# Score product behind the forward product, row sums on ScalarE, even fold among the gathered sums, backward product at the third base chunk

## What was changed

- The 8-column score product (`mean`) moves from the end of TensorE's step to right behind the forward product of the next; the maximum, exponential and reciprocal of the scores move with it, on VectorE behind the second and third gathered sum, on ScalarE behind the square.
- The row sums `xsum` are no longer a reduction on VectorE: ScalarE copies `xT` in eight pieces of 128 columns, each with an accumulated sum, and signals after each four; VectorE subtracts in two halves.
- On VectorE the even fold moves from behind the second statistics to between the scaling of the hidden rows and their low part; `fo` has one buffer in place of two. The statistics of the channel three ahead come first in the step.
- On ScalarE the copies `xn`, `fh` and `osb` come earlier in the step.
- TensorE's backward product comes after two base chunks instead of four (`BACK_AT`).
- The up weights get a staging tile of their own and are loaded and split once ahead of the loop.

```diff
@@ -822,10 +821,10 @@
                         .then_inc(S["fold_odd1"], 1)
 
                     upto(pool, "fold_odd1", r, u, 3)
-                    upto(pool, "fold_lo", r, u, 1)
+                    upto(pool, "fold_lo", r, u, 2)
                     lo, hi = odd[:, 1:Q + 1], odd[:, HALF - 1:Q - 1:-1]
-                    G.tensor_tensor(fo[:, a, 2], lo, hi, ALU.subtract).then_inc(S["fold_odd"], 1)
-                    G.tensor_tensor(fo[:, a, 3], lo, hi, ALU.add).then_inc(S["fold_odd"], 1)
+                    G.tensor_tensor(fo[:, 2], lo, hi, ALU.subtract).then_inc(S["fold_odd"], 1)
+                    G.tensor_tensor(fo[:, 3], lo, hi, ALU.add).then_inc(S["fold_odd"], 1)
                 if has(r, u, 1):
                     upto(pool, "stats2", r, u, 1)
                     G.tensor_tensor(n2[:, 0:1], c2[:, 0:1], mhalf[:, :], ALU.pow).then_inc(S["rstd2"], 1)
@@ -849,6 +848,18 @@
         def _(act):
             A = nc.scalar.activation
             def step(r, u):
+                if has(r, u, 3):
+                    a = (u + 3) % 2
+                    upto(act, "norm1", r, u, 3)
+
+                    upto(act, "fold_even", r, u, 2)
+                    upto(act, "fold_odd1", r, u, 2)
+                    A(xn[:, :], kt[:, a], ACT.Identity, scale=n1[:, a, 0:1], bias=n1[:, a, 1:2]).then_inc(S["xn_ready"], 1)
+                if has(r, u, 2):
+
+                    upto(act, "p_ready", r, u, 1)
+                    upto(act, "f_done", r, u, 2)
+                    A(sq[:, :, :], fe[:, :, :], ACT.Square, scale=1.0 / 32).then_inc(S["sq_done"], 1)
                 if has(r, u, 0):
 
                     upto(act, "smax_done", r, u, 0)
@@ -856,18 +867,6 @@
                       accum_out=soft[:, 2:3]).then_inc(S["sexp_done"], 1)
                 if has(r, u, 2):
 
-                    upto(act, "p_ready", r, u, 1)
-                    upto(act, "f_done", r, u, 2)
-                    A(sq[:, :, :], fe[:, :, :], ACT.Square, scale=1.0 / 32).then_inc(S["sq_done"], 1)
-                if has(r, u, 3):
-                    a = (u + 3) % 2
-                    upto(act, "norm1", r, u, 3)
-
-                    upto(act, "fold_even", r, u, 2)
-                    upto(act, "fold_odd1", r, u, 2)
-                    A(xn[:, :], kt[:, a], ACT.Identity, scale=n1[:, a, 0:1], bias=n1[:, a, 1:2]).then_inc(S["xn_ready"], 1)
-                if has(r, u, 2):
-
                     upto(act, "p_turned", r, u, 1, 16)
                     upto(act, "p_ready", r, u, 2)
                     A(ph[:, 0], pw[:, :], ACT.Copy).then_inc(S["p_hi"], 1)
@@ -876,10 +875,27 @@
                     upto(act, "h_turned", r, u, -1, 16)
                     upto(act, "hs_ready", r, u, 0)
                     A(hh[:, 0], hs[:, :], ACT.Copy).then_inc(S["h_hi"], 1)
+                if has(r, u, 3):
+                    a = (u + 3) % 2
+
+                    upto(act, "fold_turned", r, u, 2, 16)
+                    upto(act, "fold_odd", r, u, 3, 2)
+                    upto(act, "even_folded", r, u, 3)
+                    A(fh[:, 0], fo[:, :, :].rearrange("p a b -> p (a b)"), ACT.Copy).then_inc(S["fold_hi"], 1)
+                if has(r, u, 2):
+                    upto(act, "corr_done", r, u, 1)
+                    upto(act, "i_done", r, u, 2)
+                    A(osb[:, :], fe[:, 1, 0:M], ACT.Copy).then_inc(S["o_copied"], 1)
                 if at(r, u, -3):
 
                     act.wait_ge(down_loaded, 16)
                     A(d16[:, 0], down_st, ACT.Copy, scale=scale[:, 1:2]).then_inc(down_hi, 1)
+                if at(r, u, -2):
+
+                    act.wait_ge(half_loaded, 32)
+                    A(w16[:, 0, WH:IC], half[:, :, :], ACT.Copy, scale=scale[:, 0:1]).then_inc(w_hi, 1)
+                    act.wait_ge(up_loaded, 16)
+                    A(u16[:, 0], up_st[:, :, :], ACT.Copy, scale=scale[:, 2:3]).then_inc(up_hi, 1)
                 if has(r, u, 1):
 
                     upto(act, "norm2", r, u, 1)
...
@@ -887,35 +903,20 @@
                     t = (u + 1) % 2
                     A(x2n[:, :], x2[:, t], ACT.Identity, scale=n2[:, 0:1], bias=n2[:, 1:2]).then_inc(S["x2n_ready"], 1)
                 if has(r, u, 2):
-                    upto(act, "corr_done", r, u, 1)
-                    upto(act, "i_done", r, u, 2)
-                    A(osb[:, :], fe[:, 1, 0:M], ACT.Copy).then_inc(S["o_copied"], 1)
-                if at(r, u, -2):
-
-                    act.wait_ge(half_loaded, 32)
-                    A(w16[:, 0, WH:IC], half[:, :, :], ACT.Copy, scale=scale[:, 0:1]).then_inc(w_hi, 1)
-                if has(r, u, 3):
-                    a = (u + 3) % 2
-
-                    upto(act, "fold_turned", r, u, 2, 16)
-                    upto(act, "fold_odd", r, u, 3, 2)
-                    upto(act, "even_folded", r, u, 3)
-                    A(fh[:, 0], fo[:, a].rearrange("p a b -> p (a b)"), ACT.Copy).then_inc(S["fold_hi"], 1)
-                if has(r, u, 2):
 
                     upto(act, "vals_ready", r, u, 2)
                     A(e6[:, :], val[:, :], ACT.Exp, bias=nv0[:, :], accum_out=wsum[:, :]).then_inc(S["wexp_done"], 1)
-                if at(r, u, -1):
-
-                    act.wait_ge(half_loaded, 48)
-                    A(u16[:, 0], half[:, :, :], ACT.Copy, scale=scale[:, 2:3]).then_inc(up_hi, 1)
                 if has(r, u, 1):
                     t = (u + 1) % 2
 
                     upto(act, "base_done", r, u, -1)
                     upto(act, "t3_done", r, u, 1)
-                    A(xT[:, t, 0].rearrange("p c h -> p (c h)"), tr[:, :, :].rearrange("p a b -> p (a b)"), ACT.Copy)\
-                        .then_inc(S["xT_hi"], 1)
+                    upto(act, "sc_ready", r, u, 0)
+                    for b in range(2):
+                        for c in range(4 * b, 4 * b + 4):
+                            last = A(xT[:, t, 0, c], tr[:, b, (c % 4) * P:(c % 4 + 1) * P], ACT.Copy,
+                                     accum_out=xsum[:, c:c + 1])
+                        last.then_inc(S["xT_hi"], 1)
                 if has(r, u, 2):
                     t = u % 2
 
...
@@ -963,33 +964,35 @@
                             .then_inc(S["x2_ready"], 1)
 
             def step(r, u):
-                if has(r, u, 0):
-
-                    upto(dve, "mean_done", r, u, 0)
-                    V.tensor_reduce(soft[:, 0:1], mean[:, :], axis=AX, op=ALU.max)
-                    dve.drain()
-                    ts(soft[:, 1:2], soft[:, 0:1], -SCORE).then_inc(S["smax_done"], 1)
+                if has(r, u, 3):
+                    a = (u + 3) % 2
+                    dma_upto(dve, k_loaded, r, u, 3)
+                    stats(kt[:, a], st, mv, c1[:, a], "stats1")
                 if has(r, u, -1):
 
                     upto(dve, "acc_done", r, u, -1)
                     t = (u - 1) % 2
                     stt(x2[:, t], acc[:, :, :].rearrange("p a b -> p (a b)"), scale[:, 3:4], x2[:, t],
                         ALU.mult, ALU.add).then_inc(S["out_ready"], 1)
-                if has(r, u, 3):
-                    a = (u + 3) % 2
-                    dma_upto(dve, k_loaded, r, u, 3)
-                    stats(kt[:, a], st, mv, c1[:, a], "stats1")
+                if has(r, u, 1):
+                    upto(dve, "acc0_done", r, u, 1)
+                    gather_sum(r, u, (0, 1))
+                if has(r, u, 0):
+
+                    upto(dve, "mean_done", r, u, 0)
+                    V.tensor_reduce(soft[:, 0:1], mean[:, :], axis=AX, op=ALU.max)
+                    dve.drain()
+                    ts(soft[:, 1:2], soft[:, 0:1], -SCORE).then_inc(S["smax_done"], 1)
+                if has(r, u, 1):
+                    gather_sum(r, u, (2,))
                 if has(r, u, 0):
                     upto(dve, "sexp_done", r, u, 0)
                     V.reciprocal(soft[:, 3:4], soft[:, 2:3])
-                if has(r, u, 1):
-                    upto(dve, "acc0_done", r, u, 1)
-                    gather_sum(r, u, (0, 1))
                 if has(r, u, 2):
                     upto(dve, "p_hi", r, u, 2)
                     V.tensor_tensor(ph[:, 1], pw[:, :], ph[:, 0], ALU.subtract).then_inc(S["p_lo"], 1)
                 if has(r, u, 1):
-                    gather_sum(r, u, (2,))
+                    gather_sum(r, u, (3,))
                 if has(r, u, 0):
                     dve.drain()
                     upto(dve, "h_hi", r, u, -1)
@@ -997,16 +1000,6 @@
                     stt(hs[:, :].rearrange("p (e r) -> p e r", e=E), hps[:, :].rearrange("p (e r) -> p e r", e=E),
                         soft[:, 3:4], ex8[:, :].unsqueeze(2).broadcast_to([P, E, R]), ALU.mult, ALU.mult)\
                         .then_inc(S["hs_ready"], 1)
-                if has(r, u, 1):
-                    gather_sum(r, u, (3,))
-                if has(r, u, 0):
-                    dve.drain()
-                    upto(dve, "h_hi", r, u, 0)
-                    V.tensor_tensor(hh[:, 1], hs[:, :], hh[:, 0], ALU.subtract).then_inc(S["h_lo"], 1)
```

(140 more changed lines are left out.)

## The program it belongs to

```python
h = tok(log_dt, Lambda, x, 1024)                       # (64, 128, 1024)
# autocorrelation layer, on xh = layernorm(h)
f = rfft(xh); corr = irfft(f * conj(f))
weights, delay = top_k(corr, 6)
h = h + sum over the 6 of roll(xh, -delay) * softmax(weights)
# dense layer, on x = layernorm(h)
base = einsum('bsi,oi->bso', x, W_org)
q = einsum('bi,ki->bk', x.mean(axis=1), Wq)
coeffs = softmax(einsum('bk,ek->be', q, lora_keys) / sqrt(128))
hl = einsum('bsi,eir->bser', x, lora_down)
h = h + base + einsum('be,bser,ero->bso', coeffs, hl, lora_up)
```

## Baseline

| what | before |
|---|---|
| time, median of 3 runs (lowest to highest) | 2292.51 us (2289.16 to 2299.26) |
| profiled execution, time / span | 2293.98 us / 2292.2 us |
| TensorE busy | 1905.3 us, 83% |
| VectorE busy | 1836.8 us, 80% |
| GpSimd busy | 888.5 us, 39% |
| ScalarE busy | 797.8 us, 35% |
| share of the chain that ended last: DMA gathers `gb` | 24% |
| the same: DVE work / DVE's own queue | 24% / 20% |

### One profiled run, no edit

One profiled execution on the slowest core, in us unless ns is written; L12 is line 12 of the kernel. 1 busy time (PEld: TensorE's weight loads), 2 busy tenths in 40 slices (PEclk: granted clock), 3 DMA queues, 4 the chain that ended last, 5 costly groups with the idle time before them and its releaser, 6 DMA issues.

```text
span 2292.2 us, 31253 instructions
## 1 busy us (share of the span) xinstructions
PE 1905.3 (83%) x9620; PEld 1054.2 (46%) x9620; DVE 1836.8 (80%) x3523; ACT 797.8 (35%) x1435; POOL 888.5 (39%) x913
## 2 busy tenths in 40 slices
PE   0467426999988989999998999999998999999898
PEld 0455313444444444444444444444444444445444
DVE  8999647888888788888887888887888788888874
ACT  6799623222323222322323232222223232232221
POOL 3000033444444434444444444433444444444431
PEclk9998757999999999999999999999999999999999
DMA  5377765666666666666666666666766666666762
GB/s 205 108 222 224 226 204 163 203 205 214 220 204 212 203 198 201 205 208 217 220 210 206 216 200 203 199 202 211 220 210 206 214 198 199 197 211 212 220 184 83
DMA packets 388359, 461.92 MB, mean 202 GB/s; under 512 B 280560, under 2 KB 280944, under 8 KB 388208
## 3 DMA queue, kind: packets, MB, share of 16 engines
q1 hardware_dynamic: 342256, 293.86, 43.9%
q0 software_dynamic: 46080, 167.79, 20.6%
HBM read 260.25 MB, written 134.22 MB: 172 GB/s over the span
## 4 chain that ended last, share of the span: by engine, by line
DMA 25%; DVE 24%; DVEq 20%; issue 9%; POOLq 3%; POOL 3%; PE 2%; ACT 2%; ACTq 0%; SPq 0%
DMA gb<-k_twice,idx 24%; DVEq L959 8%; DVE part_sum L958 5%; DVEq L1008 5%; DVE ph L990 3%; POOLq L842 3%; POOL gb L844 3%; DVE hs L997 2%; DVE m L1032 2%; DVE st L941 2%; DVE evn L1013 2%; DVEq L1036 2%; DVEq L943 2%; DVE cb L1029 1%; DVE fo L1019 1%
## 5 line engine op out<-in xcount | busy, mean ns | idle before, releaser
L1113 PE MATMUL acc<-w,xT 128*128 128x512 f16 x3072 | 683.6, 379 | 0.0
L958 DVE SCALAR_TENSOR_TENSOR part_sum<-gb,wfac,part_sum 128x1024 f32<-128x1024 f32 x256 | 397.2, 1552 | 128.9 <-DMA gb<-k_twice,idx 128.1
L1113 PEld LDWEIGHTS acc<-w,xT 128*128 128x128 f16 x3072 | 300.1, 98 | 349.8
L844 POOL DMA_INDIRECT gb<-k_twice,idx x320 | 307.9, 962 | 154.2 <-issue 154.2
L1106 PE MATMUL hps<-d,xT 128*128 128x512 f16 x1536 | 345.9, 382 | 0.0
L1121 PE MATMUL acc<-u,hT 128*128 128x512 f16 x1536 | 342.2, 379 | 3.6 <-DMA hT<-hh 3.4
L1130 PE MATMUL fe<-fwd,foT 128*128 128x256 f16 x1536 | 262.0, 349 | 63.9 <-DMA foT<-fh 62.8
L1130 PEld LDWEIGHTS fe<-fwd,foT 128*128 128x128 f16 x1536 | 185.7, 124 | 124.5 <-issue 53.7
L1106 PEld LDWEIGHTS hps<-d,xT 128*128 128x128 f16 x1536 | 152.6, 99 | 172.2 <-issue 4.9
L1121 PEld LDWEIGHTS acc<-u,hT 128*128 128x128 f16 x1536 | 148.6, 98 | 174.8 <-DMA hT<-hh 7.7
L841 POOL TENSOR_TENSOR idx<-lag,rowbase 128x5 uint32<-128x5 uint32 x64 | 78.8, 1231 | 371.5 <-DVEq L1051 371.5
(11 more groups left out here) (180 smaller groups left out, 2587.6 us busy)
## 6 DMA issues: line engine op xcount, KB each, us to landing
k_twice<-kt SPq DMA_DIRECT2D x128, 512.0 KB, 3.8
k_rows<-kst SPq DMA_DIRECT2D x64, 512.0 KB, 6.3
kt<-k_rows SPq DMA_DIRECT2D x64, 512.0 KB, 8.3
kb<-k_rows SPq DMA_DIRECT2D x64, 512.0 KB, 6.7
out<-x SPq DMA_DIRECT2D x64, 512.0 KB, 8.1
gb<-k_twice,idx POOLq DMA_INDIRECT x320, 10.0
wa<-in_w_re SPq DMA_DIRECT2D x16, 256.0 KB, 2.8
wb<-in_w_im SPq DMA_DIRECT2D x16, 256.0 KB, 3.0
```

The source lines that it names most:

```text
L844: G.indirect_dma_start(gb[:, s], None, twice[u % 2], bass.IndirectOffsetOnAxis(ap=idx[:, s:s + 1], axis=0)).then_inc(gathered[s], 16)
L958: stt(part_sum[:, :], gb[:, s], wf[:, t, s:s + 1], part_sum[:, :], ALU.mult, ALU.add)
L1113: m = mm(acc[:, o], x[:, a, c], w16[:, b, c, o * 512:(o + 1) * 512], start=c == 0 and (a, b) == (0, 0), stop=False, skip_group_check=True)
```

## Forecast, written ahead of the run

The prediction took a ring of VectorE, GpSimd and gathers to bound the kernel. It summed the copy wait, earlier gathers and score cost to 0.5 to 1 us per channel, 30 to 65 us, giving 2256 us, range 2215 to 2305.

## Measured

The kernel now needs 2.7% less time.

| what | before | after |
|---|---|---|
| time, median | 2293.1 us (2289.16 to 2299.26) | 2232.95 us (2227.65 to 2234.73) |
| span of the profiled execution | 2292.2 us | 2225.9 us |
| VectorE busy | 1836.8 us | 1747.2 us |
| ScalarE busy | 797.8 us | 880.3 us |

The ratio is 0.9732 with a 95% interval of 0.9704 to 0.9759: 60 us faster, 0.94 us for each of 64 channels.

What follows compares the result with a forecast made beforehand.

Steps and rivals of the forecast that it cites:

- The row sums leave VectorE: Between the lags and the first sum on VectorE: removing 1.21 us, while gathers are in flight, alone only lengthens the gather wait.
- The load of the base rows moves about 2 us: Load delayed by about 2 us, 512 KB out of the first gathers' way; the second could land 0.5 to 1 us earlier.
- The loads move because ScalarE copies the turned rows in eight pieces: Eight accumulating ScalarE pieces, 3.2 us by estimate, delay the start value and hence the base rows' load.
- the feared stall: TensorE's backward product, 12 products earlier, waits for its turned spectrum, stalling TensorE some 3 us.
- The 0.67 us wait for the copy of the odd half goes: On VectorE's ring: ScalarE copies the odd half ahead of the normalisation, so the 0.67 us wait should go.
- The second reason given: For the copy wait's end: TensorE's backward product comes one half base product earlier.
- The scores among the sums: Maximum and reciprocal of the scores move behind the second sum on the ring, costing about 0.5 us by estimate.
- The other side: Strongest case against: TensorE stalls some 3 us, becomes the bottleneck, time rises to about 2320 us; slower had chance 0.16.
- The number given: Forecast time of the whole kernel, 2256 us, range 2215 to 2305; chance of faster 0.70.
- 33 gather waits: VectorE's gather wait in the steady loop, read as 65.2 us over 33 channels, 2.0 us each.
- a ring: Bound on each 30.3 us channel: VectorE finds lags, GpSimd makes addresses and starts five gathers, VectorE sums to the next lags.

## Review

### Why the prediction was right, and where its steps were off

The main cause of the 60 us is that the load of the base rows, and the load of the next rows behind it in the queue, start some 2.3 us later in the step, behind the issue of the first gathers. The second gather then lands 1.7 us sooner, and VectorE's sums start sooner. With that load put back early, the changed kernel keeps only 1.0% of its 2.7% (2275.6 against 2298.1 us). In the old kernel, a single added wait that holds the load back gives 56 us (2239.5 against 2295.6 us), and the second gather lands 2.1 us sooner. The second cause, sized in the old kernel alone, is the earlier copy of the backward product's odd half on ScalarE, worth 42 us there; both together gave 97 us. The rest of the change takes some 34 us of that back. Over the 32 or 33 channels between 1000 and 2000 us, each counted from the start of the address instruction:

| kernel | base load starts (median) | second gather lands (median) | second sum ends (mean) | step (mean) |
|---|---|---|---|---|
| before | 3.45 us | 12.55 us | 14.49 us | 30.32 us |
| after | 5.78 us | 10.81 us | 12.31 us | 29.32 us |
| after, load early | 3.27 us | 12.67 us | 14.30 us | 30.26 us |
| before, load late | 5.21 us | 10.44 us | 12.74 us | 29.37 us |

Step by step:

- *The row sums leave VectorE where it waits for the gathers anyway, so that alone brings nothing.* Right. With the sums put back on VectorE and the load kept late, the kernel took 2236.5 against 2298.1 us, ratio 0.9735 against the changed kernel's 0.9732. In the trace after, the 1.21 us of sums, and a wait of 0.58 us per channel for the score product that the prediction did not name (19.1 us over 33 channels), are replaced by a wait of 1.7 us per channel for ScalarE's pieces.
- *The load of the base rows moves about 2 us, and the second gather lands 0.5 to 1 us earlier.* Right in kind, and the landing sized low: the load moved 2.3 us, the second gather landed 1.7 us earlier (12.55 to 10.81 us) and the second sum ended 2.2 us earlier (14.49 to 12.31 us). Alone, in the old kernel, the late load was worth 56 us, 0.88 us per channel, as part of what is won at the sums is lost again in other waits. The Trainium skill, page "DMA: Bandwidth & Descriptors", section "Queues, rings and completion order", says that each transfer engine takes turns between the queues that hold work for it. The traces agree in kind: with nothing but the loads held back in the old kernel, the second gather's median time from issue to landing fell from 8.8 to 6.7 us, while the base load's rose from 6.6 to 8.0 us and the fifth gather's from 10.5 to 11.6 us. No run separates taking turns from another limit that the transfers share.
- *The loads move because ScalarE copies the turned rows in eight pieces, which last longer than one copy (3.2 us by estimate).* Half of the reason, and this is a step that failed. The eight pieces took 2.0 us (1203.93 to 1205.94), as they overlap and one starts every 0.25 us; that is only 1 us more than the one copy of before. But they also began 2.5 us behind the addresses instead of 0.2 us, because TensorE turned the rows only then: by the trace it had stalled for the turned spectrum and was late with its base product. So the feared stall seems to have helped to make the delay that brought the gain, and that the forecast of 2 us came out is in part luck; no run took the stall away.
- *The 0.67 us wait for the copy of the odd half goes.* Right, and in the old kernel it counted in full: the copy moved alone gave 42 us, 0.66 us per channel. In the changed kernel the wait is gone too, but its worth there was not run. The second reason given, that the backward product comes half a base product earlier, failed. It is placed earlier by a quarter of the base product (12 of 48 products) and then waits for the turned spectrum; its work ended 21.8 us behind the addresses before (1209.19 to 1231.00) and 21.9 us after (1201.48 to 1223.38). The copy's earlier place on ScalarE is what is left, and in the old kernel that place alone was enough.
- *The scores among the sums cost about 0.5 us.* Not measured alone. Late load and early copy without the rest, in the old kernel, gave 2198.6 us, so the rest of the change costs 34 us, 0.53 us per channel, of the predicted size. But that is the cost of everything else together, less what the start-up gains, and the trace shows a second share beside the scores: between second and third sum there is now only the short maximum, where a 1 us subtraction stood, so VectorE reaches the third sum before its gather has landed (a mean of 1.11 us of idle time there, against 0.02 us before). That the late load is worth 2.5% in the old kernel and 1.7% in the new one fits with it.
- *The other side: TensorE stalls about 3 us and becomes the bottleneck, 2320 us.* The stall for the turned spectrum came (86.1 us over 34 channels, 2.5 us each), the bottleneck did not move: TensorE's share of the chain that ended last rose only from 2% to 6%, and the gathers still hold 23% of it. Before, TensorE waited 79.9 us over 33 channels for the scores; that wait is gone with the product's new place, so the stall took over idle time that was there.
- *A term that the sum left out: the start-up.* The prediction has no term for the new place of the up weights. In the profiled executions 9.6 of 66.3 us are won ahead of the third channel's addresses, about 6 us of them in the second step, where the split of the up weights no longer stands. No run moved the up weights alone.

The number given, 2256 us, was too high by 23 us. The prediction's own terms (0.67 us for the copy, 0.5 to 1 us for the load, less 0.5 us for the scores) add up to 0.67 to 1.17 us per channel, 43 to 75 us; it wrote 0.5 to 1 us and 30 to 65 us, and its number stands for some 36 us, less than the terms give; the measured 60 us lie within what they give. In the old kernel the runs sized the copy at 0.66 us and the load at 0.88 us per channel; the 0.53 us of the rest is only the difference to the changed kernel and checks nothing by itself. The prediction also read 33 gather waits where its row has 62, two for most channels; its 2.0 us per channel holds all the same.

### What to carry to other kernels

Where a ring waits for a transfer, look at what other transfers start in the same microseconds: to hold back a load that nobody needs soon can be worth more than taking work off the engine that waits (56 us here). Here work removed in front of the wait only lengthened waits (with the row sums back on VectorE the kernel took 2236.5 us, without them 2233.0 us), and a wait removed behind it counted in full (42 us of 64 times 0.67 us). And an operation given an earlier place in an engine's order ends no earlier when its input arrives as late as before.

### What the runs showed of the hardware

Holding a load back changed which transfers wait, not how many bytes move (461.92 MB in both). In the old kernel with the load late, the first two gathers landed 1.1 and 2.1 us sooner and the fifth 1.2 us later, so that the median time to landing of all gathers hardly shows it (9.6 us against 10.1 us). The store of the result took 11.3 instead of 8.1 us, which no engine's wait shows. The transposing transfer of the spectrum took 5.0 instead of 3.1 us, and for that TensorE waited 25.5 us in 1000 us instead of 4.1 us.

TensorE's granted clock fell behind idle stretches, which the change moved. The columns are the stretch, its length, PE busy (instructions), granted clock, transfer share and GB/s; one step before, then one after:

```profile
1211.70:1214.30 2.60, 0.00 (x0) 1.00 1.09 200
1215.00:1219.10 4.10, 4.08 (x24) 0.62 0.95 350
```

```profile
1208.90:1211.50 2.60, 2.60 (x26) 1.00 0.88 266
...
1219.60:1221.50 1.90, 0.00 (x0) 1.00 0.76 143
1223.20:1226.00 2.80, 2.80 (x8) 0.51 0.28 110
```

Before, TensorE idled ahead of the forward product, whose 24 products then ran at a mean clock of 0.62 and took 4.1 us. After, it works through to the forward product, which runs at 1.00 and takes about 2.8 us; it idles ahead of the backward product instead, and in this step the base product behind that runs at 0.51, which is the lower of the two levels (1.2 GHz). The first half holds for the steps between 1000 and 2000 us: the clock over the forward product was below 0.7 in 25 of 32 steps before and 1.00 in all 33 after. The second half is one of the slower steps: over the 2.8 us behind the backward product the mean clock after was 0.85, the median 0.99.
